# ScalarE takes part of the weighing of gathered units, and a depthwise convolution sums in PSUM

### Which function is being tuned?

```python
x = x + L0(gn(x))   # 1x1 convolutions, a three-scale selective scan (16 states), gate, 1x1 convolution
x = x + L1(gn(x))   # attention, 8 heads, 1024 positions
x = x + L2(gn(x))   # deformable convolution, below
x = x + L3(gn(x))   # distance matrix, 20 power iterations, x times the result

# L2, per image
xproj = inp @ in_w + in_b
x1 = depthwise_conv_3x3(x) + dw_b
x1 = gelu(layernorm(x1) * ln_g + ln_b)
offset = x1 @ off_w + off_b
mask = softmax((x1 @ mask_w + mask_b).reshape(N, H, W, 16, 9), -1)
# per pixel, group (16) and tap (9): bilinear sample of xproj at a position given by offset,
# that is 4 corners of 32 channels each; the sum over 9 taps x 4 corners, weighted by mask and corner weights
out = dcn(xproj, offset, mask) @ out_w + out_b
```

### What was edited?

In four stages (steps, scan, gram, power) ScalarE multiplies the first 12, 20, 12 and 10 of a unit's 36 blocks by their weights, one activation for each block of 128x32; VectorE multiplies the rest in one instruction and waits for ScalarE's part before the reduction. The depthwise convolution works on two channel tiles at a time and sums in PSUM; ScalarE then copies each sum to x1. Beside layer 3, units are moved from power and attention to scan and prepare.

```diff
@@ -98,18 +98,25 @@
         self.bd, self.image, nc = bd, image, bd.nc
         self.sems = bd.gather_sems
         self.gathered = self.sems[0:self.NG]
-        self.prod, self.summed, self.listed, self.granted = self.sems[self.NG:self.NG + 4]
-        self.stored = self.sems[self.NG + 4:]
+        self.prod, self.summed, self.listed, self.granted, self.scaled = self.sems[self.NG:self.NG + 5]
+        self.stored = self.sems[self.NG + 5:]
         self.units = PT * G
         self.begun = self.kept = self.issued = self.ticks = 0
-        self.target = 0
-
-    def plan(self, units, ticks=0):
+        self.target = self.scaled_to = self.stage_first = self.shared = 0
+        self.split = {}
+    def plan(self, units, ticks=0, blocks=0):
         bd, nc, pool = self.bd, self.bd.nc, self.bd.nc.gpsimd
+        self.scaled_to = self.stage_first = self.target
         self.target = min(self.units, self.target + units)
+        if blocks:
+            for n in range(self.scaled_to, self.target):
+                self.shared += 1
+                self.split[n] = (blocks, self.shared)
         rows = [(n, k) for n in range(self.issued, min(self.units, self.target + self.NG - 1)) for k in range(KP)]
         if not self.issued:
             pool.wait_ge(self.listed, 1)
@@ -128,19 +135,36 @@
         self.issued += len(rows) // KP
         self.ticks += ticks
+    def scale(self, act, done, of):
+        bd, nc = self.bd, self.bd.nc
+        weights = bd.wts[:].rearrange("p n k -> p (n k)")
+        goal = self.stage_first + (self.target - self.stage_first) * done // of
+        for n in range(self.scaled_to, goal):
+            gat, (blocks, _) = bd.gat[n % self.NG], self.split[n]
+            act.wait_ge(self.gathered[n % self.NG], 16 * KP * (n // self.NG + 1))
+            for k in range(blocks):
+                block, i = gat[:, k * CG:(k + 1) * CG], n * KP * 4 + k
+                ins = nc.scalar.activation(block, block, ACT.Copy, scale=weights[:, i:i + 1])
+            ins.then_inc(self.scaled, 1)
+        self.scaled_to = max(goal, self.scaled_to)
     def weigh(self, dve):
         bd, nc, n = self.bd, self.bd.nc, self.begun
         m, g = n // G, n % G
         gat = bd.gat[n % self.NG]
+        blocks, turn = self.split.get(n, (0, 0))
         dve.wait_ge(self.gathered[n % self.NG], 16 * KP * (n // self.NG + 1))
-        v = gat[:].rearrange("p (k c) -> p k c", c=CG)
-        wv = bd.wts[:].rearrange("p n (k a) -> p (n k) a", a=1)[:, n * KP * 4:(n + 1) * KP * 4, :]\
-            .to_broadcast([P, KP * 4, CG])
+        v = gat[:].rearrange("p (k c) -> p k c", c=CG)[:, blocks:, :]
+        wv = bd.wts[:].rearrange("p n (k a) -> p (n k) a", a=1)[:, n * KP * 4 + blocks:(n + 1) * KP * 4, :]\
+            .to_broadcast([P, KP * 4 - blocks, CG])
         nc.vector.tensor_tensor(v, v, wv, ALU.mult).then_inc(self.prod, 1)
         if g == 0 and m >= 2:
             dve.wait_ge(self.stored[m % 2], 16 * (m // 2))
         dve.wait_ge(self.prod, n + 1)
+        if blocks:
+            dve.wait_ge(self.scaled, turn)
         nc.vector.tensor_reduce(bd.dcn[m % 2][:, g * CG:(g + 1) * CG],
                                 gat[:].rearrange("p (k c) -> p c k", c=CG), AX.X, ALU.add).then_inc(self.summed, 1)
         self.begun += 1
...
@@ -300,14 +324,18 @@
         if self.bg:
             eng.sem_inc(self.bg.granted, 1)
-    def background(self, block, units, first=None, then=None, ticks=0):
+    def scale(self, act, done, of):
+        if self.bg:
+            self.bg.scale(act, done, of)
+    def background(self, block, units, first=None, then=None, ticks=0, blocks=0):
         if not self.bg or not units:
             for fn in (first, then):
                 if fn:
                     block.sync(fn)
             return
-        self.bg.plan(units, ticks)
+        self.bg.plan(units, ticks, blocks)
         @block.sync
         def _(sp):
@@ -608,7 +636,7 @@
         xd_done, xd_out, lead_out, left_out, mid_out, dt_done, sp_in, sp_out, order_s = [self.sem(n) for n in names.split()]
         before = [sum(p.halves for p in passes[:i]) for i in range(len(passes) + 1)]
         with Stage(nc) as block:
-            self.background(block, self.share["steps"])
+            self.background(block, self.share["steps"], blocks=12)
             @block.tensor
             def _(pe):
@@ -670,6 +698,7 @@
                     act.wait_ge(left_out, before[i + 1])
                     nc.scalar.activation(p.bc[BC:2 * BC, :], p.xd[BC:2 * BC, :], ACT.Copy).then_inc(mid_out, 1)
+                    self.scale(act, i + 1, len(passes))
             @block.vector
             def _(dve):
@@ -730,7 +759,7 @@
         dB = [flat(PS[:, 2 + 2 * i:4 + 2 * i, :]) for i in range(2)]
         Cb = flat(PS[:, 6:8, :])
         with Stage(nc) as block:
-            self.background(block, self.share["scan"], ticks=len(runs))
+            self.background(block, self.share["scan"], ticks=len(runs), blocks=20)
             @block.tensor
             def _(pe):
@@ -784,6 +813,9 @@
                                                    scale=self.A[:, p.w, t * NS + s:t * NS + s + 1])
                     ins.then_inc(da_ready, 1)
                     self.tick(act)
+                    if u >= 2:
+                        self.scale(act, u - 1, len(runs))
+                self.scale(act, 1, 1)
             @block.vector
             def _(dve):
...
@@ -1328,6 +1360,10 @@
                         act.wait_ge(stored[m % 4], 16 * 16 * (m // 4))
                     nc.scalar.activation(xp[m % 4][:], PS[:, m % 4, :], ACT.Copy).then_inc(xp_ready, 1)
                 for t in range(CT):
+                    act.wait_ge(dw_sum, t + 1)
+                    nc.scalar.activation(x1[:, t, :].rearrange("p (a f) -> p a f", a=2),
+                                         PS[:, 4 + 2 * (t % 2):6 + 2 * (t % 2), :], ACT.Copy).then_inc(dw_ready, 1)
+                for t in range(CT):
                     act.wait_ge(cent, t + 1)
                     if t >= 2:
                         act.wait_ge(var_done, t - 1)
@@ -1352,25 +1388,30 @@
                 spread = Spread(self, dve, 26)
                 taps = [(0, 0)] + [(dy, dx) for dy in (-1, 0, 1) for dx in (-1, 0, 1) if (dy, dx) != (0, 0)]
-                before = o.n
-                for n, (dy, dx) in enumerate(taps):
-                    for t in range(CT):
-                        ys = slice(max(0, -dy), H - max(0, dy))
-                        xs = slice(max(0, -dx), W - max(0, dx))
-                        out = x1[:, t, :].rearrange("p (h w) -> p h w", w=W)[:, ys, xs]
-                        win = XN[:, t, :].rearrange("p (h w) -> p h w", w=W)[
-                            :, ys.start + dy:ys.stop + dy, xs.start + dx:xs.stop + dx]
-                        wk = self.col("dw_w", t * KP + 3 * (dy + 1) + dx + 1)
-                        if n == 0:
-                            o.mark(nc.vector.tensor_scalar(out, win, wk, self.col("dw_b", t), ALU.mult, ALU.add))
-                            continue
-                        o.wait(before + CT * (n - 1) + t + 1)
-                        ins = nc.vector.scalar_tensor_tensor(out=out, in0=win, scalar=wk, in1=out,
-                                                             op0=ALU.mult, op1=ALU.add)
-                        if n == KP - 1:
-                            ins.then_inc(dw_ready, 1)
-                        else:
-                            o.mark(ins)
+                for pair in range(0, CT, 2):
+                    before = o.n
+                    for n, (dy, dx) in enumerate(taps):
+                        for t in (pair, pair + 1):
+                            ys = slice(max(0, -dy), H - max(0, dy))
+                            xs = slice(max(0, -dx), W - max(0, dx))
+                            out = PS[:, 4 + 2 * (t % 2):6 + 2 * (t % 2), :].rearrange("p a (h w) -> p (a h) w", w=W)[:, ys, xs]
+                            win = XN[:, t, :].rearrange("p (h w) -> p h w", w=W)[
+                                :, ys.start + dy:ys.stop + dy, xs.start + dx:xs.stop + dx]
+                            wk = self.col("dw_w", t * KP + 3 * (dy + 1) + dx + 1)
+                            if n == 0:
+                                if pair:
+                                    dve.wait_ge(dw_ready, t - 1)
+                                o.mark(nc.vector.tensor_scalar(out, win, wk, self.col("dw_b", t), ALU.mult, ALU.add))
+                                continue
+                            o.wait(before + 2 * (n - 1) + t - pair + 1)
+                            ins = nc.vector.scalar_tensor_tensor(out=out, in0=win, scalar=wk, in1=out,
+                                                                 op0=ALU.mult, op1=ALU.add)
+                            if n == KP - 1:
+                                ins.then_inc(dw_sum, 1)
+                            else:
+                                o.mark(ins)
+                        if n % 2:
+                            spread()
```

(16 more changed lines are left out.)

### Where does the old version spend its time?

One profiled execution on the slowest core, in us unless ns is written; L12 is line 12 of the kernel. 1 busy time (PEld: TensorE's weight loads), 2 busy tenths in 40 slices (PEclk: granted clock), 3 DMA queues, 4 the chain that ended last, 5 costly groups with the idle time before them and its releaser, 6 DMA issues. The chain is left out here.

```text
span 14195.5 us, 99867 instructions
## 1 busy us (share of the span) xinstructions
PE 8487.1 (60%) x32544; PEld 4159.2 (29%) x32544; DVE 10033.0 (71%) x9864; ACT 2933.0 (21%) x4725; POOL 9517.5 (67%) x9221
## 2 busy tenths in 40 slices
PE   5783657346734666265734674466645567567777
PEld 3242224122413233132412232223322233233333
DVE  6756977598767976698758966697756977555543
ACT  2232113122212122121312131212202122001111
POOL 0005777777777777777777777777777667777740
PEclk7896778667866788577866787678877788888889
DMA  1012122311232123212231123212322113232210
GB/s 70 9 22 70 52 60 67 85 52 52 61 82 69 52 60 85 66 51 60 64 88 52 52 61 82 68 52 60 85 75 75 44 55 81 92 99 81 81 61 39
DMA packets 890426, 913.07 MB, mean 64 GB/s; under 512 B 692418, under 2 KB 702658, under 8 KB 880643
## 3 DMA queue, kind: packets, MB, share of 16 engines
q0 software_dynamic: 294912, 604.57, 15.2%
q1 hardware_dynamic: 594946, 301.65, 7.4%
HBM read 770.26 MB, written 135.28 MB: 64 GB/s over the span
## 5 line engine op out<-in xcount | busy, mean ns | idle before, releaser
L124 POOL DMA_INDIRECT gat<-corner_tables,idx x9216 | 9517.0, 1033 | 4149.1 <-issue 2773.8
L140 DVE TENSOR_TENSOR gat<-gat,wts 128x1152 f32<-128x1152 f32 x1024 | 1387.3, 1355 | 1658.2 <-DMA gat<-corner_tables,idx 1543.3
L144 DVE TENSOR_REDUCE dcn<-gat 128x32 f32<-128x1152 f32 x1024 | 2152.9, 2102 | 38.8
L766 PE MATMUL PS<-hc,ident 128*128 128x512 f32 (+2 forms) x4096 | 1989.2, 646 | 295.2 <-DVE hc L807 232.3
L830 DVE TENSOR_TENSOR_SCAN hs<-dA,PS 128x1024 f32<-128x1024 f32 x672 | 1532.2, 2280 | 46.6 <-ACT dA L783 18.6
L766 PEld LDWEIGHTS PS<-hc,ident 128*128 128x128 f32 x4096 | 1024.7, 283 | 931.1 <-issue 490.6
L1039 PE MATMUL PS<-ident,E 128*128 128x128 f32 x4096 | 613.0, 298 | 477.3 <-ACT ET L1108 246.9
L807 DVE TENSOR_TENSOR hc<-hs,PS 128x1024 f32<-128x1024 f32 x672 | 802.4, 1194 | 0.8 <-issue 0.8
L745 PE MATMUL PS<-bc1b,pick 96*128 96x512 bf16 x1024 | 406.3, 503 | 642.7 <-DVE hc L807 642.6
L1118 ACT ACTIVATE E<-PS,nmax 128x1024 f32<-128x1024 f32 x512 | 570.0, 1113 | 1022.6 <-DVE nmax L1175 808.4
L745 PE MATMUL PS<-bc1f,pick 96*128 96x512 bf16 x1024 | 403.1, 500 | 617.4 <-DVE hc L807 617.2
(11 more groups left out here) (241 smaller groups left out, 10840.2 us busy)
## 6 DMA issues: line engine op xcount, KB each, us to landing
gat<-corner_tables,idx POOLq DMA_INDIRECT x9216
corner_tables<-xp SPq DMA_DIRECT2D x1024, 64.0 KB, 2.2
D<-in_dist_dram SPq DMA_DIRECT2D x8, 4096.0 KB, 13.5
wqkv<-in_qkv_w_dram SPq DMA_DIRECT2D x8, 3072.0 KB, 11.2
corner_tables<-gat SPq DMA_DIRECT2D x1, 17280.0 KB, 54.9
X<-in_x_dram SPq DMA_DIRECT2D x32, 512.0 KB, 6.0
w_in<-in_in_w_dram SPq DMA_DIRECT2D x16, 1024.0 KB, 7.1
w_c<-in_c_w_dram SPq DMA_DIRECT2D x16, 1024.0 KB
```

The source lines that it names most:

```text
L124: nc.gpsimd.indirect_dma_start(bd.gat[n % self.NG][:, k * 4 * CG:(k + 1) * 4 * CG], None, bd.rows, bass.IndirectOffsetOnAxis(ap=bd.idx[:, ...
L140: nc.vector.tensor_tensor(v, v, wv, ALU.mult).then_inc(self.prod, 1)
L144: nc.vector.tensor_reduce(bd.dcn[m % 2][:, g * CG:(g + 1) * CG], gat[:].rearrange("p (k c) -> p c k", c=CG), AX.X, ALU.add).then_inc(self. ...
L766: mm = nc.tensor.matmul(PS[:, p.ybank(d, h), 0:p.hl], self.ident[:], src[:, j, h * p.hl:(h + 1) * p.hl], start=(c == 0 and j == 0), stop=( ...
```

### How fast was the old version?

| | |
|---|---|
| median of 3 runs | 14203.45 us (14203.05 to 14216.56) |
| profiled execution, its time | 14197.43 us |
| its span | 14195.5 us |
| VectorE (DVE) busy | 10033.0 us, 71% |
| GpSimd (POOL) busy | 9517.5 us, 67% |
| TensorE (PE) busy | 8487.1 us, 60% |
| ScalarE (ACT) busy | 2933.0 us, 21% |
| gathers, L124 on POOL, x9216 | mean 1033 ns |
| multiply of a unit, L140 on DVE, x1024 | mean 1355 ns |
| reduction of a unit, L144 on DVE, x1024 | mean 2102 ns |

### Faster or slower?

The kernel now needs 1.2% less time.

The changed kernel takes 14041.58 us (median of four runs, 14031.54 to 14047.15) against 14204.99 us before: a ratio of 0.9884, 95% interval 0.9872 to 0.9896, or 163 us less. Its profiled execution took 14038.31 us, with a span of 14036.7 us.

A forecast was written before the change was run, and what follows sets the result against it. GpSimd's gathers, held up by VectorE's two-SBUF-operand multiplies, were taken to set the pace. Six images gave 198 us, the last 48, image 0 lost 15: 231 us, so 13980 us, range 13880 to 14110.

The forecast's parts named there:

- The main cause: Gathers starting during VectorE's multiply of two SBUF operands take 1.78 us instead of 0.94; collisions cost about 105 us per image.
- That GpSimd and not VectorE sets the period: Where the change acts, GpSimd is never short of work, while VectorE waited 843.6 us for gathered units (3500 to 9500 us).
- The gain per image: Six images with gathers: fewer collisions in convolution, scan and steps return 33 us each, 198 us in all.
- the convolution: Depthwise convolution: sums in PSUM leave VectorE one SBUF operand less, returning 20 us per image over its whole length.
- the multiply: Scan: multiply falls from 36 to 16 blocks (1.35 to about 0.6 us), returning about 12 us; the steps 1 us.
- Image 7: Last image, scan bound by VectorE: 28 us scan, 20 convolution, 10 moved units, less 10 waiting: 48 us gained.
- Image 0: Without gathers, loses some 15 us because the second pair of channel tiles waits for ScalarE's evictions.
- That ScalarE has room: ScalarE, busy 8.04 of 50 us, can take the added work.
- The slower side named in the prediction: ScalarE, blocked on a gather or eviction, delays exponentials and convolution over 45 us per image: near 14300 us; slower 0.09.

### Why was the prediction right in direction and range, and which terms were off?

The kernel became 163 us faster; 14041.58 us lies inside the predicted 13880 to 14110 us, 62 us above the predicted 13980. The main cause is the one predicted: in images 1 to 6 GpSimd issues 1152 gathers per image almost without a pause, and a gather is held up when VectorE reads two SBUF operands as it starts. The change made a gather 33 ns shorter on average (1031 to 998 ns), 38 us per image; 5 us of that went to GpSimd's waiting for free buffers (27.1 instead of 6.8 us in 6000 us), and the period, from one image's cast of its index list to the next one's, fell from 1546.6 to 1513.3 us.

- **That GpSimd and not VectorE sets the period was right, and is shown.** When, in the kernel before, only half of each unit was reduced, which takes 1 us per unit off VectorE, the scan became 34 us shorter and the stretch from there to the end of attention 33 us longer; the period fell by 7 us. The scan of the changed kernel is also 27 us shorter, and it would be easy to stop there: a stage that becomes shorter is a gain only if what follows does not wait longer.
- **The gain per image was forecast at 33 us and measured at 33.3, in part by luck.** The gathers gave back 38 us, and the 5 us of waiting for free buffers had no term in the prediction. That wait belongs to the new convolution: with the convolution put back in SBUF alone it was 5.5 us in 6000 us. The split was off as well. I gave the convolution 20 us and the multiply 13. With the convolution put back in SBUF alone, a gather took 1010 ns, so the multiply was worth 21 ns x 1152 = 24 us; with ScalarE's part taken away alone it took 1020 ns, so the convolution was worth 13 us. Added up gather by gather in the traces before and after, what lies above 0.944 us fell from 16.6 us per image to nothing inside the convolution's sums, and from 51.8 to 31.6 us inside the multiplies, so 17 and 20 us. The multiply came out larger because cutting an instruction from 1.35 to 0.69 us takes away more than half of its collisions: fewer gathers start inside it, and each waits less long.
- **Image 7 was the term that failed: 48 us were predicted and 1.8 measured.** The prediction added 28 us for ScalarE's share of the scan, 10 us for units moved out of attention and 20 us for the convolution, and took 10 us for waiting. Up to the convolution the image gained 30 us (24 in the kernel with the copies moved, below); from the convolution's first instruction to the cast it then took 189.7 us instead of 161.4. VectorE stands 28.3 us there before the second pair of channel tiles: ScalarE takes its instructions in order, and the copies of the first pair stand behind evictions that wait for table stores. With these copies moved ahead of the evictions image 7 took 1641.1 us instead of 1663.3, and 161.8 us from the convolution on. So the 20 us were not there even without the wait: VectorE's sums take as long in PSUM as in SBUF (median 1.23 and 1.22 us), and in image 7 GpSimd does not set the pace; with only half of each unit reduced it took 1600.1 us instead of 1665.1.
- **Image 0 was named with the right cause and too small a size: 15 us were predicted, 41 measured.** VectorE waits there for 35.7 us for the same copies, of which some 31 reach the end of the stage: the copies start only after the last eviction, which ends 56 us after the convolution begins. The other 10 us arise before the convolution, and they arise as well in the run whose only edit was the half reduction (its cast of image 0 comes 9.3 us late), though its image 0 runs the code of before; so the change is not needed for them, and their cause is open.
- **That ScalarE has room was right.** 20 blocks take 4.33 us, and ScalarE is busy 26 of 50 us in the scan.
- **The slower side named in the prediction, ScalarE blocked in order, is real**, but in images 1 to 6 the 30 us that VectorE loses for it lie beside GpSimd's work and cost 4 to 5 us; only images 0 and 7 pay most of it. With the copies of the first pair moved ahead the kernel took 13967.35 us: the order of ScalarE's instructions cost 74 us between the medians, 57 us between the two profiled executions.

The Trainium skill, page "SBUF — State Buffer", section "Who interferes with whom", says that a VectorE instruction with two SBUF inputs contends with a GpSimd instruction that reads SBUF, and one with at most one SBUF input (outside the modes with two ports) does not. The trace agrees: gathers that start inside the multiply end 0.82 us after it, and beside the sums in PSUM they take 0.94 to 0.95 us. Which part of a gather it is that waits, no run here shows.

### What carries over to other kernels?

Ask first which engine never waits for anything but its own issue gap; if it is the one that issues gathers, look at the durations of its instructions, not only at their number, and lay the long ones beside what VectorE runs at that moment. A shorter stage is not yet a gain: compare the time from one fixed instruction to the same one in the next round. And when work moves to another engine, look at what already stands in that engine's queue ahead of it: copies behind evictions that wait for stores cost here 57 to 74 us, beside the 163 that the change gained.

### What did the runs show of the hardware that was not expected?

The hold-up goes one way. In the kernel before, a gather began just before a multiply, and the next began inside it, shortly before its end:

```profile
4705.44 0.94 POOL L124 DMA_INDIRECT gat<-corner_tables,idx  x1 [0.31 <-issue]
4705.47 1.36 DVE L140 TENSOR_TENSOR gat<-gat,wts 128x1152 f32<-128x1152 f32 x1
4706.69 0.95 POOL L124 DMA_INDIRECT gat<-corner_tables,idx  x1 [0.30 <-issue]
```

The multiply took its usual 1.36 us beside the first gather, and that gather its usual 0.94 us: a multiply that starts after the gather neither waits nor holds it up. In the whole trace 197 multiplies began within 0.13 us after a gather; they took 1.36 us on average, and these gathers 0.94 us. The second gather started while the multiply ran and ended 0.81 us after it, at 4707.64; with 0.14 us of the multiply left, that cost it 0.01 us. So only gathers that start inside the multiply lose time, and each loses about what is left of it less 0.13 us. Both the number of such gathers and the loss of each shrink with the multiply's length, and half the length costs far less than half: over the scans of images 1 to 6 in the two traces, what the gathers take above 0.943 us each was 24.3 us per image with 36 blocks (37 of 425 gathers took over 0.97 us) and 4.3 us with 16 blocks (16 of 419), less than a fifth.

Two SBUF operands are not the only case. The normalization's scaling XN<-X of 128x1024, with one tensor operand, from SBUF to SBUF, held up all 42 gathers that began inside it in the kernel before, to 1.26 us on average. The first instruction of a convolution's sum has the same shape: from SBUF to SBUF it took 0.81 us and held up 14 of 21 gathers, with the result in PSUM 1.34 us and none of 26. Why these hold a gather up and the reduction does not, no run here shows.
